# Decoder layer on one core: SyncE's writes and skewed reads of heads alternate one by one instead of two and two

## The chip, the cores and the metric

The kernel is one decoder layer (self-attention with relative positions, cross-attention, a mixture of experts), written for one core of a Trainium2 chip. Its time is the device time of one execution in microseconds (us). A change counts by the ratio of the median times before and after it.

## The reference

The layer works on x of shape 4 x 512 x 128 and on a context of 4 x 77 x 128, all in float32, with 16 heads of 8 columns. Only the first part is touched by the change:

```python
q = (xn @ Wq + bq).reshape(b, s, H, HD)
k = (xn @ Wk + bk).reshape(b, s, H, HD)
val = (xn @ Wv + bv).reshape(b, s, H, HD)
p = (pe @ Wpos).reshape(s, H, HD)
AC = jnp.einsum('bihd,bjhd->bhij', q + u, k)
BD = jnp.einsum('bihd,jhd->bhij', q + v, p)
BD = _relative_shift(BD)          # row i is moved by i places
attn = jax.nn.softmax((AC + BD) / math.sqrt(d), axis=-1)
out = jnp.einsum('bhij,bjhd->bihd', attn, val).reshape(b, s, d) @ Wf + bf
...
x = _layernorm(x + attn(x));  x = _layernorm(x + xattn(x, ctx));  x = _layernorm(x + ffn(x))
```

[...]

## The kernel before, in words

**Work and order.** Self-attention takes the first half of the kernel. There are 4 batches x 16 heads = 64 heads, called h = 0 to 63 here, and each has 4 units of 128 query rows, 256 units in all. One step of the loops on TensorE and VectorE is one unit. The order on every engine is written out by hand; engines meet through semaphores.

**The trip of one head.** TensorE computes the position scores of two neighbouring heads together (`positions`, L601), four row pairs for the two heads 2k and 2k+1. ScalarE copies each from PSUM to the SBUF tile `staged` (`row_pair`, L362; the first few partly on VectorE, L453). `staged` has four slots, one per head modulo 4. SyncE then writes the head to the DRAM tensor `bd_rows` with two transfers: the rows (L239, 1026 KB) and a second copy of every sixteenth row (L241, 64 KB). These two are W(h) below; both count on the semaphore `w_land`. Later SyncE reads the head back from a skewed address (`read`, L263, 1024 KB) into the tile `bd`, a ring of five head slots. That is R(h). VectorE's `negate` (L463) adds it to the content scores and waits at a head's first unit for the read's landing.

**What each waits for.** W(2k) and W(2k+1) wait for the same thing, the last row pair of heads 2k and 2k+1 (`s_row`), since the two heads are made together. R(h) waits for the landing of W(h), and for `negate` to be through with head h - 5, whose ring slot it takes. ScalarE's `row_pair` for the first rows of heads 2k+4 and 2k+5 waits for the landing of W(2k) and W(2k+1), both parts of each, since it overwrites their slots of `staged`. TensorE's `positions` reuses one PSUM tile, so it waits for ScalarE's copy before.

**The queue.** All these transfers are issued by SyncE, in one program order, and a wait at the head of that order holds everything behind it. `write` and `read` are called in the loop at L267. At h = 7 the loop also issues nine loads of weights for the cross-attention (L280), about 1 MB.

Of the kernel before, what the change touches and what calls it, by code (L numbers as in the profile page):

```python
# [84 lines left out]
def self_attention(nc, t, ident, epsc, attn, psum, xr, c, c_loaded):  # L85
    with ExitStack() as ctx:
# [97 lines left out]
        HEADS = N // QB  # L184
# [28 lines left out]
        def rows(h):  # L213

            return padded[h // 4 % 3, h % 4, 1:RUNS + 1, 0:RUN_ROWS * ROW].rearrange("g (p c) -> g p c", c=QB * ROW)

        def next_rows(h):

            return padded[h // 4 % 3, h % 4, 0:RUNS, RUN_ROWS * ROW:RUN_ROWS * ROW + ROW]

        def shifted(h):

            skew = RUN_PITCH - RUN_ROWS
            return flat[h // 4 % 3, h % 4, RUN_PITCH + S:RUN_PITCH + S + RUNS * skew].rearrange("(g w) -> g w", g=RUNS)[
                :, 0:RUN_ROWS * S].rearrange("g (p c) -> g p c", c=QB * S)

        with nc.Block() as block:
            @block.sync
            def _(sp):
                def write(h):  # L230
                    last = h // 2 * QB + QB - 1
                    if last < EARLY:
                        sp.wait_ge(s_row, last // 2 + 1)
                        sp.wait_ge(s_row_early, last // 2 + 1)
                    else:
                        sp.wait_ge(s_row, last + 1 - EARLY // 2)
                        if last - QB < EARLY:
                            sp.wait_ge(s_row_early, EARLY // 2)
                    sp.dma_start(rows(h), staged[:, h % 4, :, :].rearrange("p r j -> p (r j)")  # L239
                                 ).then_inc(w_land[h % 4], 16)  # L240
                    sp.dma_start(next_rows(h), staged[0::P // RUNS, h % 4, 0, :]).then_inc(w_land[h % 4], 16)  # L241

                def load_x(q):
                    sp.dma_start(x[:, 4 * q:4 * q + 4, :],
                                 t["x"][q].rearrange("(p t) d -> p t d", t=QB)).then_inc(x_in[q], 16)

                load_x(0)
                sp.dma_start(ident[:], t["ident"]).then_inc(id_in, 16)
                sp.dma_start(wst[:], t["wst"]).then_inc(w_in, 16)
                load_x(2)  # L250
                for dst, src in ((wv[:], t["wv"]), (bvb[:], t["bv"].to_broadcast([P, P]))):
                    sp.dma_start(dst, src).then_inc(v_in, 16)
                def read(h):
                    sp.wait_ge(w_land[h % 4], 32 * (h // 4 + 1))
                    if h == 2:
                        sp.wait_ge(pp, HG)
                    if h == 3:
                        sp.wait_ge(pl, HG)
                    if h == 4:
                        sp.wait_ge(xe, B)  # L260
                    if h >= RING:
                        sp.wait_ge(s_neg, QB * (h - RING + 1))
                    sp.dma_start(bd[:, h % RING, :, :].rearrange("p r j -> p (r j)"),  # L263
                                 shifted(h)).then_inc(r_land[h % RING], 16)

                sp.wait_ge(padz, 1)
                for h in range(HEADS + 2):  # L267
                    if h < HEADS:
                        write(h)
                    if h >= 3 and h % 2:  # L270
                        read(h - 3)
                        read(h - 2)
                    if h == 7:
                        for dst, src in ((c["wf"][:], t["wf"]), (c["bf"][:], t["bf"].to_broadcast([P, D])),
                                         (c["bo"][:], t["bo"].to_broadcast([P, D])), (c["negc"][:], t["negc"]),
                                         (c["wq2"][:], t["wq2"].rearrange("g e r -> e g r")),
                                         (c["wk2"][:], t["wk2"].rearrange("g e r -> e g r")),
                                         (c["wv2"][:], t["wv2"]), (c["wo2"][:], t["wo2"]),
                                         (c["ctx"][:], t["ctx"].rearrange("b m d -> m b d"))):
                            sp.dma_start(dst, src).then_inc(c_loaded, 16)  # L280
# [1395 lines left out]
```

## Time and profile before

| | before |
|---|---|
| median of 3 runs | 749.5 us (745.41 to 750.85) |
| the profiled execution | 745.8 us |
| its span, first to last instruction | 744.0 us |
| TensorE busy | 684.4 us (92%) |
| VectorE busy | 592.3 us (80%) |
| ScalarE busy | 567.5 us (76%) |
| GpSimd busy | 346.8 us (47%) |
| DMA, bytes moved | 148.56 MB |
| heads written, per head | 64, 1026 KB + 64.1 KB |
| heads read, per head | 64, 1024 KB |

The shares are over the whole span. The page also has a strip of the span in 40 equal slices of 18.6 us, a digit for each: the busy share of the 16 DMA engines in tenths, and the GB/s they moved. A transfer is issued by an engine's queue at one time and lands at a later time, when its semaphore has its full count; the profile gives both.

### The profile page before, as it was taken

To read this page: it belongs to the slowest core of one execution; us is meant where nothing else is said; L and a number is where in the kernel's file an instruction comes from. 1 tells how busy PE (TensorE), PEld (TensorE's weight loads), DVE (VectorE), ACT (ScalarE), POOL (GpSimd) and SP (SyncE) were. 2 spreads that over 40 slices of the span, in tenths; PEclk is the share of its full clock that TensorE was granted. 3 is DMA by queue.
4 is the path that set the end of the run, shared out by engine and by line. 5 is a ranking of instruction groups with operands and counts; after the bars stand their busy time and mean duration, and the time that the engine had idled before them with its cause. 6 is when DMAs were issued, how large, how long until landed. Compare 5 with 4: busy or idle time off the path is not lost. (4 is left out here: it accounts for less than half of the span.)

```text
span 744.0 us, 16532 instructions
## 1 busy us (share of the span) xinstructions
PE 684.4 (92%) x5708; PEld 507.0 (68%) x5708; DVE 592.3 (80%) x1471; ACT 567.5 (76%) x868; POOL 346.8 (47%) x357
## 2 busy tenths in 40 slices
PE   4889999999999999999988879999689999999993
PEld 1456666666766667666766537888668888888882
DVE  4678788887887888888886778885778888888877
ACT  3667887787878878788754669997388888888881
POOL 4447776677766777667888012215002112221100
PEclk8599999999999999999999999999599999999997
DMA  3899999999999999999970200000001110000001
GB/s 124 333 386 373 392 397 400 395 402 371 380 378 380 382 372 376 383 380 371 384 302 3 86 0 2 1 0 2 0 1 30 28 29 0 28 28 28 1 1 56
DMA packets 33362, 148.56 MB, mean 200 GB/s; under 512 B 5851, under 2 KB 12303, under 8 KB 16911
## 3 DMA queue, kind: packets, MB, share of 16 engines
q1 hardware_dynamic: 32431, 146.63, 51.7%
q10 hardware_dynamic: 864, 1.05, 0.4%
q8 instruction: 40, 0.66, 0.3%
q14 instruction: 27, 0.22, 0.1%
HBM read 75.18 MB, written 72.49 MB: 198 GB/s over the span
## 5 line engine op out<-in xcount | busy, mean ns | idle before, releaser
L299 POOL TENSOR_SCALAR neg<-neg,nmax 128x512 f32<-128x512 f32 x128 | 214.4, 1675 | 94.5 <-DVE nmax L463 91.5
L463 DVE CUSTOM_DVE_ANT_0 neg<-psum,bd 128x512 f32<-128x512 f32 x256 | 175.4, 688 | 62.2 <-PE psum L615 60.5
L362 ACT ACTIVATE staged<-psum 128x1024 f32<-128x1024 f32 x121 | 124.4, 1028 | 54.1 <-PE psum L601 49.8
L369 ACT ACTIVATE probT<-psum 128x512 f32<-128x512 f32 x256 | 150.3, 596 | 17.3 <-PE psum L623 15.0
L623 PE MATMUL psum<-ident,neg 128*128 128x128 f32 x1024 | 153.9, 273 | 3.1 <-POOL neg L299 1.8
L623 PEld LDWEIGHTS psum<-ident,neg 128*128 128x128 f32 x1024 | 125.6, 140 | 30.5 <-issue 8.2
L615 PE MATMUL psum<-ksz,qus 128*128 128x512 f32 x256 | 134.4, 525 | 0.0
L1412 DVE TENSOR_TENSOR hl<-hf,hh 128x512 fp32r<-128x512 f32 x128 | 93.1, 759 | 22.0 <-ACT hh L1368 22.0
L1364 ACT ACTIVATE hf<-psum,b 128x512 f32<-128x512 f32 x128 | 88.6, 692 | 22.7 <-PE psum L1507 13.6
L1368 ACT ACTIVATE hh<-psum,b 128x512 fp32r<-128x512 f32 x128 | 87.6, 685 | 0.0
L601 PE MATMUL psum<-pos,qvs 32*128 32x512 f32 x256 | 64.3, 507 | 16.1 <-issue 10.4
L615 PEld LDWEIGHTS psum<-ksz,qus 128*128 128x128 f32 x256 | 48.1, 188 | 36.5 <-issue 29.0
L469 DVE TENSOR_SCALAR neg<-neg,nmax 128x512 f32<-128x512 f32 x128 | 70.4, 550 | 0.0
L639 PE MATMUL psum<-probT,vz 128*32 128x128 f32 x2048 | 69.2, 276 | 0.6 <-ACT probT L369 0.6
L639 PEld LDWEIGHTS psum<-probT,vz 128*32 128x32 f32 x2048 | 52.0, 109 | 11.3 <-issue 10.3
L1277 POOL CAST pickw<-pick 128x128 fp32r (+1 forms) x8 | 2.3, 292 | 121.6 <-PE psum L1529 121.6
L601 PEld LDWEIGHTS psum<-pos,qvs 32*128 32x128 f32 x256 | 24.5, 189 | 43.9 <-issue 32.4
L353 ACT ACTIVATE hi<-psum,biasm,lom 128x512 fp32r<-128x512 f32 x48 | 37.4, 779 | 21.0 <-DVE qvs L442 14.7
L1507 PE MATMUL psum<-x2Th,w1h 128*128 128x512 f32 x128 | 51.1, 399 | 0.7 <-DVE gate_p L1421 0.7
L1529 PE MATMUL psum<-hh,w2h 128*128 128x512 f32 x128 | 51.0, 398 | 0.2
L1507 PE MATMUL psum<-x2Th,w1l 128*128 128x512 f32 x128 | 50.8, 397 | 0.0
L1529 PE MATMUL psum<-hh,w2l 128*128 128x512 f32 x128 | 50.6, 396 | 0.0
(167 smaller groups left out, 1166.4 us busy)
## 6 DMA issues: line engine op xcount, KB each, us to landing
bd_rows<-staged SPq DMA_DIRECT2D x64, 1026.0 KB, 6.3
bd<-bd_rows SPq DMA_DIRECT2D x64, 1024.0 KB, 9.5
bd_rows<-staged SPq DMA_DIRECT2D x64, 64.1 KB, 6.5
w<-in_w SPq DMA_DIRECT2D x16, 256.0 KB, 3.0
out<-final SPq DMA_DIRECT2D x4, 256.0 KB, 2.0
wst<-in_wst SPq DMA_DIRECT2D x1, 520.0 KB, 5.0
xr<-in_x SPq DMA_DIRECT2D x2, 256.0 KB, 4.5
xr<-in_x ACTq DMA_DIRECT2D x2, 256.0 KB, 6.8
```

The costliest lines, as they stand in the source:

```text
L299: pool.tensor_scalar(neg[:, n % NEGS, :], neg[:, n % NEGS, :], nmax[:, n % NEGS:n % NEGS + 1], None, ALU.subtract).then_inc(s_sub, 1)
L362: act.activation(staged[:, 2 * hp:2 * hp + 2, r, 1:ROW], psD, ACT.Copy).then_inc(s_row, 1)
L369: act.activation(probT[:, blk % 2, n % 4, :, :], psT[n % 2].rearrange("p (j i) -> p j i", j=QB), ACT.Exp, scale=-1.0).then_inc(s_exp, 1)
L463: v.tensor_tensor_reduce(neg[:, n % NEGS, :], psA[n % 2], bd[:, h % RING, n % QB, :], -SCALE, HUGE, ALU.add, ALU.min, nmax[:, n % NEGS:n % ...
L601: last = pe.matmul(bank[:, a, :], qvs[band, it % 2, r * P:(r + 1) * P], pos[band, it % HG, :], start=True, stop=True)
L615: pe.matmul(psA[n % 2], qus[:, it % 3, r * P:(r + 1) * P], ksz[:, it % 2, h, :], start=True, stop=True).then_inc(s_ac, 1)
L623: last = pe.transpose(psT[n % 2][:, j * P:(j + 1) * P], neg[:, n % NEGS, j * P:(j + 1) * P], ident[:])
L639: last = pe.matmul(psO[BAND * r:BAND * r + BAND, 0:P], vz[:, it % 2, j, h, :], probT[:, blk % 2, r, j, :], start=j == 0, stop=j == QB - 1)
L1364: act.activation(hf[:, c, :], psum[:, c, :], ACT.Gelu_apprx_tanh, bias=w.b1[:, par, c:c + 1]).then_inc(s["gelu"], 1)
L1412: v.tensor_tensor(hl[:, k % 2, c, :], hf[:, c, :], hh[:, k % 2, c, :].bitcast(F32), ALU.subtract).then_inc(s["gelu_low"], 1)
L1507: last = pe.matmul(psum[:, c, :], parts[0][a][:, par, c * P:(c + 1) * P], parts[1][x][:, b * S:(b + 1) * S], start=(a, x) == PASSES[0], st ...
L1529: last = pe.matmul(psum[:, bankY + k % 2, :], parts[0][a][:, par, c, :], parts[1][x][:, k % 2, c, :], start=c == 0 and (a, x) == PASSES[0] ...
```

## The change

In the loop that issues writes and reads, a step with odd h (from 3) issued R(h-3) and R(h-2), and a step with even h no read. Now every step from 3 issues one read, R(h-3), and the loop runs one step longer so that the last read is issued. No transfer is added or dropped, and no size, wait or buffer is changed. No other engine's program changes.

```diff
                 sp.wait_ge(padz, 1)
-                for h in range(HEADS + 2):
+                for h in range(HEADS + 3):
                     if h < HEADS:
                         write(h)
-                    if h >= 3 and h % 2:
+                    if h >= 3:
                         read(h - 3)
-                        read(h - 2)
                     if h == 7:
                         for dst, src in ((c["wf"][:], t["wf"]), ...
```

The order on SyncE's queue, just after the nine weight loads at h = 7, from W(8) on. L239 and L241 are a head's write, L263 its read, and what a row waits for stands behind it. Before:

```order
L280 DMA c_ctx<-in_ctx 77x4x128
L239 DMA bd_rows<-staged 32x4x2052 [waits s_d_rows]
L241 DMA bd_rows<-staged 32x513
L239 DMA bd_rows<-staged 32x4x2052 [waits s_d_rows]
L241 DMA bd_rows<-staged 32x513
L263 DMA bd<-bd_rows 128x1x2048 [waits s_negated,s_rows_written2]
L263 DMA bd<-bd_rows 128x1x2048 [waits s_negated,s_rows_written3]
```

And now:

```order
L279 DMA c_ctx<-in_ctx 77x4x128
L239 DMA bd_rows<-staged 32x4x2052 [waits s_d_rows]
L241 DMA bd_rows<-staged 32x513
L263 DMA bd<-bd_rows 128x1x2048 [waits s_negated,s_rows_written1]
L239 DMA bd_rows<-staged 32x4x2052 [waits s_d_rows]
L241 DMA bd_rows<-staged 32x513
L263 DMA bd<-bd_rows 128x1x2048 [waits s_negated,s_rows_written2]
```

R(5), which stood ahead of the weight loads, now stands behind W(8), and so between the two writes of its step; R(7) in the same way goes from behind R(6) to behind W(10).

The first steps on SyncE, the difference from R(0) on:

```order
 L263 DMA bd<-bd_rows 128x1x2048 [waits s_rows_written0]
+L239 DMA bd_rows<-staged 32x4x2052 [waits s_d_rows_early,s_d_rows]
+L241 DMA bd_rows<-staged 32x513
 L263 DMA bd<-bd_rows 128x1x2048 [waits s_rows_written1]
 L239 DMA bd_rows<-staged 32x4x2052 [waits s_d_rows_early,s_d_rows]
 L241 DMA bd_rows<-staged 32x513
-L239 DMA bd_rows<-staged 32x4x2052 [waits s_d_rows_early,s_d_rows]
-L241 DMA bd_rows<-staged 32x513
 L263 DMA bd<-bd_rows 128x1x2048 [waits a_pos_psum,s_rows_written2]
```

W(4) is moved ahead of R(1); R(0) and R(2) keep their places among the writes.

## Rows read from the trace of the kernel before

**Rows 1.** The page: busy times; DMA share and GB/s in 40 slices; the reads.
```profile
PE 684.4 (92%) x5708; PEld 507.0 (68%) x5708; DVE 592.3 (80%) x1471; ACT 567.5 (76%) x868; POOL 346.8 (47%) x357
...
DMA  3899999999999999999970200000001110000001
GB/s 124 333 386 373 392 397 400 395 402 371 380 378 380 382 372 376 383 380 371 384 302 3 86 0 2 1 0 2 0 1 30 28 29 0 28 28 28 1 1 56
...
bd<-bd_rows SPq DMA_DIRECT2D x64, 1024.0 KB, 9.5
```

**Rows 2.** Windows: length, busy (count) by engine, TensorE clock, DMA share, GB/s.
```profile
60.00:140.00 80.00, 77.12 (x808) 54.44 (x805) 64.62 (x190) 63.29 (x93) 58.03 (x55) 1.00 1.02 392
140.00:380.00 240.00, 233.30 (x2459) 166.50 (x2462) 198.03 (x584) 192.19 (x281) 175.85 (x170) 1.00 0.98 380
```

**Rows 3.** Timeline of SyncE's queue, 299 to 323 us: start, length, what.
```profile
299.57 0.56 SPq L239 DMA_DIRECT2D bd_rows<-staged  x1
...
300.82 1.31 SPq L239 DMA_DIRECT2D bd_rows<-staged  x1
302.18 0.81 SPq L241 DMA_DIRECT2D bd_rows<-staged  x1
303.08 2.86 SPq L263 DMA_DIRECT2D bd<-bd_rows  x2
311.45 0.56 SPq L239 DMA_DIRECT2D bd_rows<-staged  x1
...
322.65 0.56 SPq L239 DMA_DIRECT2D bd_rows<-staged  x1
```

**Rows 4.** Windows of 3 to 7 us, columns as in rows 2.
```profile
301.50:305.50 4.00, 4.00 (x50) 3.00 (x51) 3.84 (x10) 3.62 (x7) 2.75 (x2) 1.00 1.02 417
305.50:309.50 4.00, 4.00 (x44) 2.87 (x46) 3.33 (x12) 3.77 (x7) 2.44 (x2) 1.00 1.00 340
...
313.50:317.50 4.00, 4.00 (x52) 2.90 (x50) 3.08 (x11) 3.12 (x6) 3.78 (x4) 1.00 1.00 402
317.50:321.50 4.00, 4.00 (x49) 2.61 (x47) 2.69 (x9) 2.98 (x5) 3.52 (x4) 1.00 0.96 334
...
367.00:370.00 3.00, 3.00 (x29) 2.48 (x31) 2.70 (x9) 2.61 (x5) 2.21 (x2) 1.00 1.01 418
...
375.00:378.00 3.00, 2.85 (x42) 1.97 (x32) 3.00 (x10) 1.60 (x3) 2.10 (x2) 1.00 1.02 319
378.00:385.00 7.00, 5.73 (x63) 4.32 (x62) 5.78 (x21) 2.92 (x6) 6.55 (x11) 1.00 1.01 421
```

**Rows 5.** Second transfer of W(51): issue to landing; then ScalarE's timeline, reuse of its slot.
```profile
DMA to landing us min/median/max: 6.9/6.9/6.9
...
312.59 1.03 ACT L362 ACTIVATE staged<-psum 128x1024 f32<-128x1024 f32 x1
```

**Rows 6.** ScalarE's timeline early, and all its waits for writes, 60 to 360 us.
```profile
106.22 1.03 ACT L362 ACTIVATE staged<-psum 128x1024 f32<-128x1024 f32 x1 [1.23 <-DMA bd_rows<-staged]
...
ACT staged L362 <- DMA bd_rows<-staged: 3.0, 4, 1.2
```

**Rows 7.** R(60): issue, time to landing; then VectorE's timeline, first use.
```profile
L263 SPq DMA_DIRECT2D bd<-bd_rows x1: 1279/1279/1279, 371.8 to 371.8; - x1
...
DMA to landing us min/median/max: 8.6/8.6/8.6
...
383.54 0.69 DVE L463 CUSTOM_DVE_ANT_0 neg<-psum,bd 128x512 f32<-128x512 f32 x1
```

**Rows 8.** R(49), issued 304.5 us: time to landing; then VectorE's timeline, first use.
```profile
DMA to landing us min/median/max: 9.1/9.1/9.1
...
325.12 0.69 DVE L463 CUSTOM_DVE_ANT_0 neg<-psum,bd 128x512 f32<-128x512 f32 x1
```

**Rows 9.** SyncE's timeline at the start: R(2) and R(3), then W(6); VectorE's, head 3.
```profile
36.12 1.64 SPq L263 DMA_DIRECT2D bd<-bd_rows  x2
45.43 0.56 SPq L239 DMA_DIRECT2D bd_rows<-staged  x1
...
59.38 0.69 DVE L463 CUSTOM_DVE_ANT_0 neg<-psum,bd 128x512 f32<-128x512 f32 x1
```

## The prediction

> **What bounds the kernel now.** I read the page first. TensorE is busy 684.4 of 744.0 us, and the strip of the DMA engines shows nines from the third slice to the twentieth and almost nothing after it [rows 1]. The change touches transfers of self-attention alone, so only that half matters. Its windows come next: from 140 to 380 us TensorE is busy 233.3 of 240 us at a granted clock of 1.00, so TensorE sets the pace. But the DMA engines have a share of 0.98 there, and 1.02 between 60 and 140 us [rows 2]. The share adds the times of packets, so 1.02 is a queue that never runs dry. Two resources are full together, and the second has almost no room.
>
> The queue's timeline gives the rhythm. W(50), W(52) and W(54) start at 299.57, 311.45 and 322.65: a pair of heads takes 23.08 / 2 = 11.54 us, and SyncE stands idle from 305.9 to 311.45 waiting for the next rows [rows 3]. So the issue costs are not the limit, and a transfer's place in the order is what counts.
>
> Who waits for a transfer today? ScalarE waited for writes four times in 300 us, 3.0 us in all. The longest, 1.23 us before 106.22, is early, where the queue never runs dry [rows 6]. By 300 us there is slack: the last part of W(51), issued at 302.18, lands 6.9 us later at 309.1, and its slot is reused at 312.59, 3.5 us later [rows 3, 5]. A read has more: R(49), issued at 304.5, lands at 313.6 and is first used at 325.12 [rows 8]. At the end it is less: R(60), issued at 371.8, lands at 380.4, and VectorE takes it at 383.54, 3.1 us later [rows 7].
>
> **The change, part by part.** No bytes and no transfers are added. What moves is each odd read. Call T the moment when the rows of a pair are ready. The order from T was W, W, R, R; it is W, R, W, R, and the first read is the odd one of the pair before.
>
> *The odd read goes out later.* R(2k-3) used to be issued at about T + 5 of the step before, and now goes out just behind W(2k) of the next T. For R(49) that is about 311.45 + 1.2 (one write's issue) = 312.7 in place of 304.5. With a landing of 9.1 us it would be there at 321.8, 3.3 us before its use at 325.12 [rows 3, 8]. At the start R(3), issued by 37.8, now stands behind W(6) and goes out at about 46.7, which leaves 12.7 us to 59.38 against the median 9.5 of a read [rows 1, 9]. No wait, but the margins of odd reads fall from about 11 to about 3 us. R(1) and R(5) move the same way and R(5) passes the weight loads; I cost both at nothing, because the next write's transfer fills the engines meanwhile. If that cover is missing, one of them costs up to 2.5 us once.
>
> *The second write stands behind a read.* Reads alone run at 421 GB/s [rows 4], so 1.05 MB is 2.5 us. W(51)'s last part would land at 309.1 + 2.5 = 311.6, still 1.0 us before 312.59. Where the queue is never dry nothing changes by this, since there R(2k-3) was ahead of that write anyway. So the reordering by itself costs nothing, but takes the slack.
>
> *Every read now follows a write.* This is the term I take to decide. While W(50) and W(51) run the engines move 417 GB/s; in the 4 us in which they go over from W(51) to R(48), 340. A step later it is 402 and 334, and at W(63) to R(60), 421 beside 319. The way back, R(59) to W(62) between 367 and 370, is 418 [rows 4]. The share stays 0.96 to 1.02 in the slow stretches, so the engines are occupied but slower. Lost per switch from write to read: 4 x (417 - 340) / 417 = 0.74 us; 4 x (402 - 334) / 402 = 0.68; 3 x (421 - 319) / 421 = 0.73. Before, each odd h from 3 to 63 has one such switch, 31 in all. Afterwards every h from 3 to 63 has one, 61. So 30 are added. Their price is bounded below by 0 (if what is lost belongs to the pair of long bursts, or if engines that have gone over cover for those that have not) and above by 0.74. I take 0.6 us: the windows of 4 us reach beyond the 2.5 us of one read, so part of the loss they show belongs to a second read that now has a write ahead of it. Added: 30 x 0.6 = 18 us of DMA time.
>
> *What covers it.* Idle DMA time: between 140 and 380 us the share lies 0.04 under the full 1.02, which is 0.04 / 1.02 x 240 = 9.4 us; between 60 and 140 there is none [rows 2]. Then the slack of R(60), 3.1 us. What is left is 18 - 9.4 - 3.1 = 5.5 us. It appears first as ScalarE's wait for the landing of the second write, then as TensorE's for ScalarE's copy. ScalarE absorbs about 1.2 us of one such wait, since 3.0 us of them today sit beside a TensorE busy 97% [rows 2, 6]; against it stands the slack of the single late read at the start. I leave both out.
>
> **The sum.** Profiled execution: 745.8 + 5.5 = 751.3 us. It lies 3.7 us under the median of the runs, 749.5, so on their scale the sum is 749.5 + 5.5 = 755.0 us, 0.7% slower. About 1% (7.5 us) is what a measurement of this kernel can tell from no change; the three runs themselves spread over 0.7%.
>
> **The rivals.**
>
> 1. *The switch costs nothing more, no change.* The engines are 16 separate rings which change over at different times. With more switches the two directions may overlap, and the loss may be that of a long read burst starting. For it: going from reads to writes costs nothing [rows 4]. Against it: the loss came each time a read followed a write. Then every landing stays inside its slack (1.0 us for the second write, 3 us for reads), TensorE keeps its 11.54 us and the time is 749.5, at most 2.5 us more when one unit less waits in the queue at the end. The Trainium skill bears on this: "HBM Reference", Specifications (TRN2), says that one core streaming alone reaches about 425 GB/s, bounded by its 16 DMA engines, and makes no difference of direction. By that a pair's transfers would need about 10.2 us and never decide. The trace agrees for reads alone (421) and not for stretches with a switch (319 to 340). Chance 0.27, of it 0.02 for a gain over 1%.
>
> 2. *The full price or more, clearly slower.* The queue of DMA becomes the bound. The place is a pair of heads: 11.54 us less the idle 0.45 (0.04 / 1.02 of it) is 11.1 us of DMA work; with 0.74 more it is 11.8, over TensorE's 11.54. It decides from 11.54 on, that is from a price of 0.45 us. At the full 0.74, 30 x 0.74 = 22 us less 12.5 of cover is 9.7 us: 759. If the odd reads' margin of 3 us also breaks, since a fuller queue makes every landing later, VectorE waits as well, at most for some 5 us: 764. For it: between 60 and 140 us there is no idle time at all, so every switch there is paid, and ScalarE is already at its limit. Chance 0.29.
>
> 3. *Faster by shorter bursts.* The first write of each pair no longer stands behind the odd read in the early queue, and ScalarE's 3.0 us of waits go. Since these are largely absorbed already, the gain is under 3 us: 747 to 749. Only if alternation also raised the rate over 417 could more come, and TensorE would take none of it after 140 us. Chance 0.06, of it 0.03 for over 1%.
>
> My forecast, a price between 0.4 and 0.65 us and 0 to 7.5 us more, has 0.38.
>
> **Numbers.** Likeliest 755.0 us. The range reaches down to the runs' low end under rival 1 (745) and up to rival 2 with part of VectorE's waits (764). Faster by over 1%: 0.05. Slower by over 1%: 0.29 of rival 2, and 0.02 from the upper edge of the forecast, 0.31. Within 1%: 0.64.
>
> **What would show it.** The reading windows around each W to R change should show some 340 GB/s twice per pair, and the DMA share from 140 to 380 us should rise from 0.98 to 1.01 or 1.02. ScalarE's wait for `bd_rows<-staged` should rise from 3.0 us to some 10 us and be spread to the end of self-attention. The distance between W(2k) and W(2k+2) should go from 11.54 to 11.6 or 11.7 us, with TensorE waiting for `staged`. VectorE should wait for no read before the last four heads. The rest of the kernel, from cross-attention on, should be the same and only start later. I am wrong if the share stays at 0.98 with the same pace (rival 1), if the pace is 11.8 (rival 2), or if the first waits appear at VectorE's `negate` for odd heads, which would say that the late issue of the odd reads and not the rate decides.

## The result: 0.6 to 0.8% slower, and the profile after

| | before | changed |
|---|---|---|
| median | 748.2 us (744.3 to 750.9, 9 runs) | 753.6 us (747.9 to 757.6, 9 runs) |
| ratio | | 1.0077, 95% interval 1.0049 to 1.0104 |
| span of the profiled execution | 744.0 us | 750.2 us |

A second set of runs of the same changed kernel gave 1.0061 (1.0035 to 1.0086). So the change costs some 4.6 to 5.8 us. The forecast was 5.5 us.

The page of the changed kernel, its DMA strips in 40 slices, the lines that answer to [rows 1]:

```profile
DMA  3899999999999999999992200000001100111001
GB/s 123 327 324 355 376 391 374 374 365 356 385 359 372 360 357 399 365 380 375 361 412 111 85 1 1 2 0 2 0 1 29 28 14 15 28 28 28 1 1 56
```

The nines reach one slice further and the GB/s under most of them are lower: 365, 356, 385, 359 where before stood 402, 371, 380, 378. The same bytes take longer. The windows, columns as in [rows 2] (length, busy time and count of PE, PEld, DVE, ACT, POOL, TensorE clock, DMA share, GB/s):

```profile
60.00:140.00 80.00, 77.84 (x811) 55.09 (x810) 65.20 (x192) 64.08 (x95) 59.32 (x59) 1.00 1.02 371
140.00:380.00 240.00, 229.86 (x2414) 163.16 (x2413) 192.21 (x567) 186.66 (x276) 171.63 (x164) 1.00 1.00 372
```

TensorE's clock is full in both kernels, but it is busy 229.9 of 240 us where it was 233.3. The DMA share has risen from 0.98 to 1.00 and the rate has fallen from 380 to 372 GB/s. The timeline of SyncE's queue in three steps, which answers to [rows 3]:

```profile
307.84 0.53 SPq L239 DMA_DIRECT2D bd_rows<-staged  x1
308.41 0.60 SPq L241 DMA_DIRECT2D bd_rows<-staged  x1
309.11 1.24 SPq L263 DMA_DIRECT2D bd<-bd_rows  x1
310.39 0.79 SPq L239 DMA_DIRECT2D bd_rows<-staged  x1
311.22 0.71 SPq L241 DMA_DIRECT2D bd_rows<-staged  x1
312.03 0.55 SPq L263 DMA_DIRECT2D bd<-bd_rows  x1
319.71 0.53 SPq L239 DMA_DIRECT2D bd_rows<-staged  x1
...
330.90 0.53 SPq L239 DMA_DIRECT2D bd_rows<-staged  x1
```

The order is write, read, write, read, and SyncE still stands idle from 312.6 to 319.7: issuing is not the limit. The pace is taken over 25 pairs, from W(10) to W(60), first before and then in the change:

```profile
69.00 0.56 SPq L239 DMA_DIRECT2D bd_rows<-staged  x1
...
357.56 0.56 SPq L239 DMA_DIRECT2D bd_rows<-staged  x1
```

```profile
73.86 0.53 SPq L239 DMA_DIRECT2D bd_rows<-staged  x1
...
365.88 0.53 SPq L239 DMA_DIRECT2D bd_rows<-staged  x1
```

A pair of heads takes (365.88 - 73.86) / 25 = 11.68 us where it took (357.56 - 69.00) / 25 = 11.54. Windows cut between 309 and 331 us answer to [rows 4]:

```profile
309.30:311.30 2.00, 2.00 (x16) 1.43 (x20) 1.97 (x8) 1.90 (x3) 1.56 (x1) 1.00 1.03 431
311.30:314.80 3.50, 3.50 (x45) 2.41 (x44) 2.74 (x8) 3.13 (x6) 1.91 (x2) 1.00 1.09 387
314.80:316.30 1.50, 1.50 (x12) 1.01 (x10) 1.47 (x6) 1.50 (x3) 0.81 (x1) 1.00 0.80 217
316.30:319.30 3.00, 3.00 (x47) 2.25 (x45) 2.39 (x7) 2.12 (x4) 2.05 (x2) 1.00 1.02 421
321.20:323.20 2.00, 2.00 (x42) 1.65 (x40) 2.00 (x6) 1.26 (x2) 1.94 (x5) 1.00 1.02 426
323.20:325.70 2.50, 2.50 (x23) 1.73 (x15) 1.58 (x7) 2.48 (x5) 2.34 (x3) 1.00 1.04 337
325.70:328.20 2.50, 2.50 (x14) 1.59 (x12) 1.88 (x8) 2.24 (x4) 2.34 (x3) 1.00 0.99 257
328.20:331.20 3.00, 3.00 (x46) 2.23 (x44) 1.79 (x7) 2.16 (x4) 1.97 (x2) 1.00 1.00 407
```

The low stretch of each pair is two adjoining windows here: 387 and 217 in the first pair, 337 and 257 in the second, between stretches of 407 to 431. Worked out as in the prediction, against 426, it loses 1.1 us in the first pair and 1.5 in the second, where a pair lost 0.68 to 0.74 before.

Who waits is told by the waits from 60 to 360 us (waiting engine and line, releaser: us in total, times, longest), and by ScalarE's timeline at one place. W(51)'s second part, issued at 311.22, took 10.6 us to land where it had taken 6.9 [rows 5]:

```profile
ACT staged L361 <- DMA bd_rows<-staged: 21.8, 20, 2.3
...
PEld psum L600 <- ACT staged L361: 5.5, 11, 1.1
...
PE psum L600 <- ACT staged L361: 2.7, 5, 0.8
...
DMA to landing us min/median/max: 10.6/10.6/10.6
...
321.94 1.03 ACT L361 ACTIVATE staged<-psum 128x1024 f32<-128x1024 f32 x1 [1.13 <-DMA bd_rows<-staged]
```

ScalarE's waits for writes rose from 3.0 us in four places [rows 6] to 21.8 us in twenty, and 5.5 + 2.7 = 8.2 us of waits for ScalarE's copy stand at TensorE. It had waited 0.2 us for that copy before. The 25 pairs became only 3.5 us longer, so part of these waits stands where TensorE waited for something else before. At 321.94 ScalarE starts just when the write has landed, 311.22 + 10.6 = 321.8.

The reads did not set the pace. R(50), issued at 323.87, landed 12.7 us later and was still in time. Only at the end of self-attention, where heads follow faster, does VectorE's timeline show waits for them:

```profile
383.16 0.69 DVE L462 CUSTOM_DVE_ANT_0 neg<-psum,bd 128x512 f32<-128x512 f32 x1 [0.29 <-DMA bd<-bd_rows]
...
388.61 0.69 DVE L462 CUSTOM_DVE_ANT_0 neg<-psum,bd 128x512 f32<-128x512 f32 x1 [0.95 <-DMA bd<-bd_rows]
...
394.05 0.69 DVE L462 CUSTOM_DVE_ANT_0 neg<-psum,bd 128x512 f32<-128x512 f32 x1 [1.59 <-PE psum L622]
```

These are heads 58, 59 and 60. R(60) was issued at 380.6 and landed 13.4 us later, at 394.0, so the third wait is its too, although the row names TensorE. From W(62) to the last head's first `negate` both kernels take the same (367.9 to 397.8, and 376.4 to 406.5), so these waits fell beside others.

### The profile page after: what moved, and what is told of

It reads as the page before. It is cut to its first block and busy times, and to the rows that moved or that the text cites. A ratio compares the mean times of both kernels' runs of the same rounds, so it can differ in the third digit from the quotient of the medians.

```text
span 750.2 us, 16532 instructions
## 1 busy us (share of the span) xinstructions
PE 688.3 (92%) x5708; PEld 509.0 (68%) x5708; DVE 589.8 (79%) x1471; ACT 564.2 (75%) x868; POOL 346.3 (46%) x357
## 5 line engine op out<-in xcount | busy, mean ns | idle before, releaser
L1411 DVE TENSOR_TENSOR hl<-hf,hh 128x512 fp32r<-128x512 f32 x128 | 93.0, 758 | 22.1 <-ACT hh L1367 22.0
L468 DVE TENSOR_SCALAR neg<-neg,nmax 128x512 f32<-128x512 f32 x128 | 68.2, 533 | 0.0
L1506 PE MATMUL psum<-x2Th,w1h 128*128 128x512 f32 x128 | 51.2, 400 | 0.7 <-DVE gate_p L1420 0.7
```

What stands on the lines that cost most here:

```text
L1411: v.tensor_tensor(hl[:, k % 2, c, :], hf[:, c, :], hh[:, k % 2, c, :].bitcast(F32), ALU.subtract).then_inc(s["gelu_low"], 1)
L1506: last = pe.matmul(psum[:, c, :], parts[0][a][:, par, c * P:(c + 1) * P], parts[1][x][:, b * S:(b + 1) * S], start=(a, x) == PASSES[0], st ...
```

## The experiments

Two theories. **Switch**: each change from write to read costs DMA time, and the 30 added ones push the write's landing past ScalarE's reuse of `staged`. **Place**: what costs is that the odd reads go out some 8 us later and that the queue holds one transfer less when a pair starts. The pace below is always W(10) to W(60) on SyncE's timeline, divided by 25.

### The late odd reads without the added switches

```diff
-                for h in range(HEADS + 2):
+                for h in range(HEADS + 3):
                     if h < HEADS:
                         write(h)
-                    if h >= 3 and h % 2:
-                        read(h - 3)
-                        read(h - 2)
+                    if h >= 5 and h % 2:
+                        read(h - 4)
+                    if h >= 3 and h % 2:
+                        read(h - 3)
+                    if h == HEADS + 2:
+                        read(h - 3)
```

> The kernel before, with each odd read issued one step of two heads later, as in the change, but behind both writes: write, write, read, read, 31 switches as before. Theory A (the added switches cost the time): pace of 11.53 us per pair, at most 1 us over the kernel before, ratio 0.998 to 1.003. Theory B (the late odd read and the lost unit in the queue cost it): 3 to 6 us slower, ratio 1.004 to 1.008, as the change.

Measured: ratio 1.0013 (0.9995 to 1.0032), pace 11.54 us, and not one wait of ScalarE for a write from 60 to 360 us. VectorE waits 2.5 us for reads of heads 57 and 59. From 140 to 380 us the window is nearly that of the kernel before, with TensorE at 232.8 us:

```profile
140.00:380.00 240.00, 232.79 (x2435) 165.73 (x2433) 196.30 (x577) 192.72 (x281) 174.27 (x166) 1.00 0.98 379
```

The late odd read is not what slows the pace.

### The added switches without late reads

```diff
                 for h in range(HEADS + 2):
                     if h < HEADS:
                         write(h)
-                    if h >= 3 and h % 2:
-                        read(h - 3)
+                    if h >= 2:
                         read(h - 2)
```

> Writes and reads alternate as in the change, 61 switches, but step h reads head h - 2 instead of h - 3, so that no read is issued later than in the kernel before. Theory A: as slow as the change, ratio 1.004 to 1.010, pace 11.6 to 11.7 us per pair, ScalarE waits for writes of about 20 us. Theory B: as the kernel before, ratio within 0.002 of 1.

Measured: ratio 1.0086 (1.0061 to 1.0110), pace 11.72 us. Every read from head 10 to 56 lands at least 7 us before its use. The window and the waits:

```profile
140.00:380.00 240.00, 230.38 (x2399) 163.44 (x2388) 192.45 (x567) 187.07 (x277) 171.86 (x163) 1.00 1.01 372
...
ACT staged L361 <- DMA bd_rows<-staged: 22.1, 19, 2.4
```

All of the loss is there with the alternation alone. The pair of experiments decides between late reads and alternation. It does not yet say that a switch has a price of its own, since alternation also puts a read ahead of each second write. At W(51) the second write landed 4.5 us later after the start of its pair than before (311.22 + 10.6 - 307.84 = 14.0 us against 302.18 + 6.9 - 299.57 = 9.5). The read ahead of it explains 2.5 us of that, and the slack was 3.5 us, so by these rows the read alone would not have made ScalarE wait. No run adds the read without the switch.

### The change once more

> The changed kernel once more, on the chip of the others. Ratio 1.005 to 1.010. Of the 8.6 us that self-attention ended later in its profile, 4.9 lay before the fifth pair of heads, where the profile shows TensorE at half clock in another place than in the profile of before; if that is chance, it is another number in this profile (0 to 5 us), while the pace of the later pairs (11.68 us) and ScalarE's waits for writes (23 us) come again.

Measured: ratio 1.0061, pace 11.66 us, waits of ScalarE for writes 16.8 us from 60 to 360 us (18.4 us in all, less than the expected 23), and the same start as in the first profile of the change: 53.1 us from the first write to W(10).

### The transfers alone, in an endless queue

These kernels compute nothing. SyncE issues the same 64 head writes and 64 skewed reads with the waits that their buffers need and no others. `GROUP, LAG` is `2, 2` for two and two, `1, 3` for one by one, `4, 4` for four and four:

```python
for h0 in range(0, HEADS + LAG, GROUP):
    for h in range(h0, h0 + GROUP):
        if h < HEADS:
            write(h)
    for h in range(h0 - LAG, h0 - LAG + GROUP):
        if 0 <= h < HEADS:
            read(h)
```

> A kernel of the transfers alone: the 64 head writes (both parts) and 64 skewed reads of the first kernel in its order, two writes, two reads, with no other engine at work and the queue always full. Theory A (a switch from write to read costs DMA time): a pair of heads takes about 11.1 us, so the 64 heads some 355 us, with a stretch of 330 to 340 GB/s once per pair. Theory B (no cost of a switch, the slow stretches come from the attention loop around the transfers): 4.33 MB per pair at 417 to 421 GB/s, 10.3 us, some 330 us.

> The same transfers alone, in the order of the change: write, read, write, read. Theory A: 30 to 31 more switches at 0.6 to 0.74 us, so 18 to 23 us longer than two and two. Theory B: the same time within 2 us. If rings that switch at different times cover for each other, the difference is between 0 and 10 us.

> The same transfers alone, four writes then four reads. 16 switches in place of 32. Theory A: 10 to 12 us shorter than two and two, and about 28 to 35 shorter than one by one. Theory B: the same time.

Measured (one run each): two and two 359.1 us, one by one 357.7, four and four 360.4. The order made no difference of the size that the theory of the switch had given, and what there is goes the other way. In this form the theory fell. The windows of one by one show how (columns: length, busy time of POOL, TensorE clock, DMA share, GB/s):

```profile
20.00:60.00 40.00, 0.00 (x0) 1.00 1.01 376
60.00:100.00 40.00, 0.00 (x0) 1.00 1.02 399
100.00:140.00 40.00, 0.00 (x0) 1.00 1.02 413
140.00:340.00 200.00, 0.00 (x0) 1.00 1.02 420
```

The rate starts at 376 and rises to 420, the rate of reads alone in the kernel before. So there is a cost at the start and it goes away, with switches as many as ever. In the same window two and two have 418 and four and four 412. In the long bursts of four and four a switch can still be found late in the run:

```profile
150.00:160.00 10.00, 0.00 (x0) 1.00 1.02 417
160.00:163.50 3.50, 0.00 (x0) 1.00 1.05 358
163.50:170.00 6.50, 0.00 (x0) 1.00 1.00 420
```

The fourth run is one by one and leaves the small second write out of the loop; each of the twelve slots in DRAM gets its own once, ahead of the loop.

```diff
-GROUP, LAG, SMALL = 1, 3, True
+GROUP, LAG, SMALL = 1, 3, False
```

> One by one, but the small second write of each head (32 rows of 2052 bytes) is left out of the loop; the twelve slots get theirs once at the start. If the loss belongs to the switch, it stays: the time falls only by what 64 KB per head cost, 52 to 64 times 0.2 us, 10 to 13 us, and its own start of some 10 us is added. If the small write just ahead of a read is what slows the engines, the slow stretches go and the time falls by 25 us or more.

Measured: 350.1 us, 7.6 less than with the small writes, with the start of 9 us for the twelve small writes in it. So in this queue the 64 small writes cost some 16 us, 0.25 us each on average. Its windows show that this is two things:

```profile
40.00:60.00 20.00, 0.00 (x0) 1.00 1.02 421
60.00:100.00 40.00, 0.00 (x0) 1.00 1.01 416
```

The slow start, 376 and 399 GB/s with the small writes, is over at 40 us without them. At 420 GB/s it cost an estimated 40 x (44 + 21 + 7) / 420 = 7 us in the run with them, and the rest, 9 to 10 us, is about what their 4.2 MB take at 420 GB/s. That the small write just ahead of a read is the whole cause is excluded by a later run, in which the low stretches stay without it. That it has a part in how long they go on is not excluded.

This led to a third theory. **Joint switch**: suppose that each transfer is split over the 16 DMA engines, and that each engine works through its parts, its ring, at its own pace. Where all of them go from writing to reading together, the rate would fall; where they have drifted apart, some would write while others read and nothing would be lost. An endless queue would let them drift. In the kernel SyncE waits for rows in every pair, so the queue runs nearly dry, and the rings would come together again.

### The transfers alone, in bursts

After each pair SyncE waits for all landings. Two and two, and the edit to one by one:

```diff
                 for h in range(0, HEADS, 2):
                     write(h)
-                    write(h + 1)
                     if h >= 4:
                         read(h - 4)
+                    write(h + 1)
+                    if h >= 4:
                         read(h - 3)
                     all_landed(h + 1, h - 3)
```

> The transfers alone in bursts of one pair of heads: write, write, read, read, then SyncE waits until all have landed before the next burst, so that the 16 rings start every burst together as they do where the queue runs dry. Theory C (the loss belongs to a switch from write to read that all rings make together; rings that have drifted apart cover for each other, which is why the endless queue showed none): each burst has one stretch near 340 GB/s, and a burst takes about 10.3 + 0.6 us and some 3 us of latency, 13.5 to 14.5 us. Theory B (the slow stretch in the kernel comes from the engines that compute beside it): no slow stretch.

> The same bursts in the order write, read, write, read. Theory C: 30 bursts with one more joint switch each, 0.4 to 0.74 us, so the whole is 12 to 22 us longer than the bursts of two and two. Theory B: the same time within 2 us.

Measured: 458.6 and 495.2 us, 36.6 us for 30 added switches. From SyncE's timelines a burst takes (425.87 - 24.45) / 29 = 13.84 us and (460.87 - 24.50) / 29 = 15.05 us. An added switch costs 1.21 us here, more than the 0.4 to 0.74 expected. Windows of one burst of each, first two and two, then one by one:

```profile
150.00:155.00 5.00, 0.00 (x0) 1.00 1.02 414
155.00:158.50 3.50, 0.00 (x0) 1.00 0.95 293
158.50:160.50 2.00, 0.00 (x0) 1.00 1.03 426
```

```profile
160.80:162.80 2.00, 0.00 (x0) 1.00 1.09 435
162.80:167.30 4.50, 0.00 (x0) 1.00 0.90 219
167.30:169.30 2.00, 0.00 (x0) 1.00 1.02 431
169.30:172.30 3.00, 0.00 (x0) 1.00 1.02 350
```

Between writes at 414 or more and reads at 426 stands a stretch at 293: 3.5 x (414 - 293) / 414 = 1.0 us lost. One by one there are two; the first loses 4.5 x (431 - 219) / 431 = 2.2 us and the second 3 x (431 - 350) / 431 = 0.6. That is 1.8 us more in this one burst, against 1.21 by the length of a burst. No compute engine was at work, so the slow stretches belong to the transfers themselves. The two kinds of queue show that it depends on how the queue runs: transfers of the same sizes in the same order lose 1.2 us per added switch when each burst starts fresh, and nothing when the queue never ends. Bursts differ in one thing more, the queue runs empty between them, and no run separates this from the state of the rings.

The drift itself can be seen. A transfer raises its semaphore by 16, and the trace has the time of each of these counts. From the first to the last count of a read pass 0.3 to 1.9 us in the bursts, from start to end. In the endless queue it is 0.8 to 2.0 us for the first eight reads, and after 140 us the median is 6.1 us one by one and 8.0 us two and two. So the parts of a transfer do drift apart in an endless queue and not in bursts. The kernels lie between: from 140 us on the median is 1.7 us before and 3.4 us in the change, so their parts are never wholly together. But one run speaks against drift as the only condition: without the small writes the rate was 421 from 40 to 60 us, at a spread of 1.3 to 1.7 us. The joint switch is supported by this, not shown.

### Less DMA work in both orders

The small second write is left out from head 12 on, with the counts of `w_land` to match.

```diff
-                    sp.dma_start(next_rows(h), ...).then_inc(w_land[h % 4], 16)
+                    if h < 12:
+                        sp.dma_start(next_rows(h), ...).then_inc(w_land[h % 4], 16)
```

> The changed kernel with the small second write left out from head 12 on, so that the copies of every sixteenth row in DRAM are stale. Order and switches stay as in the change; 64 KB per head less. Theory A (the DMA engines are the bound, so less DMA work must help although no order changes): most of the loss goes, pace back to 11.53 to 11.56 us, ScalarE's waits for writes under 6 us, ratio 0.999 to 1.003. Theory B: nothing changes, ratio 1.005 to 1.008.

> The kernel before with the small second write left out from head 12 on (stale copies in DRAM). Its order leaves the DMA engines idle already, so less DMA work should bring nothing: ratio 0.997 to 1.002, pace 11.53 to 11.54 us. If the small writes also cost the kernel before something, it is faster by more than 0.3%. Its first 80 us are those of the kernel before, and so a second look at where TensorE's half clock falls there: if the place is chance, the fifth pair's rows can be up to 5 us later than in the first profile although nothing in that stretch differs.

Measured: in the order of the change 1.0056 (1.0034 to 1.0077), pace 11.59 us, ScalarE's waits for writes 12.7 us. In the order before 0.9992 (0.9975 to 1.0008), pace 11.55 us. The second is as expected. The first is half a miss: more than half of the added time per pair went (11.68 to 11.59 of 11.54), but the waits did not fall under 6 us, and the ratio hardly moved. The window of the first:

```profile
140.00:380.00 240.00, 232.57 (x2437) 165.59 (x2439) 196.08 (x575) 190.68 (x280) 173.79 (x165) 1.00 1.00 367
```

The share stays 1.00 with 3% fewer bytes, so the engines need about as long for less. That fits a joint switch that gets dearer as the queue runs nearer to dry, but no run shows it by itself. Of the 4.2 us that this kernel is slower, the pace explains 25 x 0.04 = 1 us; the rest stays open. The low stretch at the switches is there without the small writes, so they are not its cause:

```profile
304.80:308.00 3.20, 2.48 (x17) 1.73 (x15) 3.17 (x12) 2.28 (x4) 1.33 (x1) 1.00 1.02 430
308.00:313.00 5.00, 5.00 (x54) 3.31 (x53) 4.21 (x12) 4.41 (x8) 2.72 (x3) 1.00 1.00 321
...
314.00:317.00 3.00, 3.00 (x46) 2.26 (x45) 2.38 (x8) 2.13 (x4) 2.00 (x3) 1.00 1.02 429
```

### The kernel before, once more: the start

> The kernel before, unchanged: ratio 0.998 to 1.002, pace 11.54 us. If the place of TensorE's half clock at the start is chance, the time from the first rows (20 us) to W(10) is not 49.0 us again but anywhere up to the 53 us that the changed kernel's profiles show. If it is 49.0 again, the 4 us at the start belong to the changes of order.

Measured: ratio 0.9994 (0.9978 to 1.0009), pace 11.54 us. From the first write to W(10) it took 52.1 us, not 49.0. The windows of 45 to 60 us in the first profile of before, in this one, and in the change:

```profile
45.00:60.00 15.00, 12.57 (x98) 8.59 (x98) 12.17 (x34) 12.70 (x19) 10.27 (x11) 1.00 1.02 398
```

```profile
45.00:60.00 15.00, 12.57 (x83) 7.66 (x82) 10.45 (x26) 11.18 (x16) 7.62 (x5) 0.89 1.01 391
```

```profile
45.00:60.00 15.00, 12.78 (x49) 7.47 (x48) 9.71 (x25) 11.11 (x15) 6.93 (x4) 0.77 0.98 334
```

TensorE's granted clock was 1.00, 0.89 and 0.77 in this stretch, one of its two levels being half. So 3.1 of the 4.2 us that the first two profiles differ by in the start came by chance in an unchanged kernel, and these windows fit that it is where the half clock fell. The time comes back in part: from the last `negate` to the end the first profile of before took 343.5 us, with a granted clock of 0.83 from 435 to 445 us, and the second 341.1 us, with 1.00 there.

| kernel | ratio | first write to W(10) | pace | ScalarE for writes |
|---|---|---|---|---|
| before, three profiles (one with few small writes) | | 49.0, 52.1, 50.5 us | 11.54 to 11.55 us | 0 to 3.0 us |
| late odd reads, two and two | 1.0013 | 53.1 | 11.54 | 0 |
| the change, two profiles | 1.0077, 1.0061 | 53.1, 53.1 | 11.68, 11.66 | 21.8, 16.8 |
| alternating, no late read | 1.0086 | 51.2 | 11.72 | 22.1 |
| the change, few small writes | 1.0056 | 52.2 | 11.59 | 12.7 |

## Why the prediction was right, point by point

**What bounds the kernel.** As forecast: TensorE sets 11.54 us per pair and the DMA engines are just under it. Taking bytes away from the kernel before brought nothing.

**The reordering by itself costs nothing but takes the slack.** For reads this was right as far as the pace goes (late odd reads: 11.54 us). The margin of odd reads came out at 1.1 to 3 us in place of the forecast 3.3. That of even reads fell too, from some 7 to some 2.5 us at heads 40 to 56, which was not forecast: they landed after some 12 us in place of 8. That VectorE would wait for no read before the last four heads missed by little: the first waits are at heads 58 and 59. Those waits cost nothing that can be seen at the end of self-attention. For the second write it was not right: its slot was expected to have 1.0 us left at the place of W(51), and there ScalarE waited 1.13 us. The write was to land 2.5 us later and landed 4.5 us later. The added switch ahead of it was costed in the sum but not in this landing.

**Every read now follows a write.** This step carried the sum, and its size was somewhat high: 0.6 us of DMA time per added switch was taken. In the kernel the pace rose by 0.14 us. Of the idle 0.45 us per pair about half went by the share (1.00 of 1.02), which makes the price an estimated 0.36 us (the shares have two digits, so about 0.1 either way); had all of it gone, it would be 0.59. The share was forecast to rise to 1.01 or 1.02 and did not, and the low stretches were deeper than the forecast 340 GB/s. I had also read the price as fixed. It lay between nothing in an endless queue and 1.21 us in fresh bursts. Rival 1's mechanism, rings that cover for each other, fits the endless queue and the spread of the counts there. Why it does not win in the kernel, where that spread is smaller and the queue nearly runs dry once per pair, is argued and not shown.

**What covers it.** 9.4 us of idle DMA time was to be used up first, and 3.1 us of R(60)'s slack after it. The slack went to the end, with waits of VectorE on top. Of the idle time only about half was used, 0.02 / 1.02 x 240 = 4.7 us, and the pace fell all the same: what decides is that one landing comes too late in each pair, not that the engines have no idle time left. ScalarE's wait was to be some 10 us and was 21.8 us; more of it than I thought is absorbed.

**The sum.** 5.5 us forecast, 5.8 and 4.6 us measured (ratios 1.0077 and 1.0061 of 748 us), so the size is right, but by luck in part. By the shares, 30 switches cost an estimated 30 x 0.36 = 11 us and not 18, and idle time covered 4.7 us and not 9.4; the two misses nearly cancel. Nor are its parts all mine. From W(10) to W(62) the changed kernel took 302.6 us against 298.9, 3.7 us by the pace. The rest, 1 to 2 us, I had not forecast. The profiles put it at the start: 53 us to W(10) in both of the change against 50.5 us as the mean of three of before. What of that is the clock's place and what the order of the first reads stays open: late odd reads have the same 53.1 us and still only 1.0013, and a profile of an unchanged kernel with a late start made up for most of it behind self-attention.

**Rule and rows.** The Trainium skill, "HBM Reference", Specifications (TRN2), has about 425 GB/s for one core streaming alone. The trace agrees for the endless queue, 412 to 420 GB/s in the three orders once it has run for 140 us, and disagrees for the stretches around a switch, 217 to 358.

**Rival 2** had the right place, and its threshold of 0.45 us per switch lies within the measured 0.36 to 0.59. At its full price of 0.74 us it did not come. **Rival 3** is excluded: both sets of runs were slower, ScalarE's waits grew, and no order of all the transfers moved more than 420 GB/s over 40 us.

## What to carry to other kernels

Where writes and reads share a queue that runs dry now and then, keep each direction together: here every added switch from write to read cost about half a microsecond of DMA time (0.36 to 0.59 us). Before reordering a queue whose share is near full, as 0.98 was here, add up the idle time per period and compare it with the number of added switches. Then follow the landing that stands behind the added switch: here it was too late while about half of the idle time was still there. A microbenchmark of such transfers must have the rhythm of the kernel: in an endless queue the order made no difference, in bursts it made 8%.

## What the runs showed of the hardware

The rate of the same mixed transfers rose over the first 140 us of an endless queue, from 376 to 420 GB/s one by one and from 382 to 418 two and two. Without the small writes it was 421 from 40 us on. In bursts that start from an empty queue one switch from write to read cost 1.0 us of DMA time in the first order and 2.2 us where it came after a single write, the engines being occupied (share 0.90 to 0.95) but moving 219 to 293 GB/s. I had not expected either. The 16 counts of one read spread over 6 to 8 us late in an endless queue and over 0.3 to 1.9 us in bursts. What happens inside the rings at a switch no run shows.
